# Batch 0 of a block-attention and mixture-of-experts kernel in halves of eight heads, its maxima turned on the chip, router logits with tokens on partitions

### Which function is being tuned?

```python
scores = einsum('bhsd,bhjkd->bhsjk', q, kb) * SCALE       # key blocks of 32
scores = where(diag_mask, -inf, scores)
w = softmax(scores, axis=-1)                              # within each key block
w = w * include                                           # blocks up to the query's own
out = einsum('bhsjk,bhjkd->bhsd', w, vb) / (sum(w) + 1e-6)
x = x + out_merged @ Wo.T
...
logits = layernorm(x) @ router_gate.T
topk_scores, topk_idx = top_k(softmax(logits), 2)         # renormalised to sum 1
h = up * silu(gate)                                       # per token and chosen expert
x = x + sum over the two experts of score * (h @ expert_down[e])
```

### What does the change do?

Batch 0 runs its query and key projections, splits, stores and stack loads in two halves of eight heads. Its maxima are split per half and transposed head by head, so that a copy on ScalarE (`mc`) puts them straight into the query stack without DRAM; the other batches still use `mT` and `mS`. The maxima's parts are laid out by token tile in all batches, so `ms` has twice as many instructions of half the size. The router's product has tokens on partitions (eight matmuls of 16 columns), and a copy and an add on VectorE take the place of `lS` and `lt`. The order lists of all engines and the list of PSUM banks are rewritten; the second clearing of a value buffer (`z0.1`) moves behind the first two layer norms on GpSimd.

```diff
-    xres0 w0.0 xload1 w0.1-2 xload2 w0.3 qP0 w0.4 kP0 w0.5 xload3 w0.6 stack0 qP1 kP1 w0.7-8 xload4 stack1
-    w0.9-10 mS0 qP2 kP2 xload5 w0.11-12 mS1 xload6 stack2 qP3 xres1 kP3 mS2 stack3 xload7 qP4 xres2 kP4 stack4
...
+    xres0 xload1 w0.0-2 xload2 w0.3 qP0.0 kP0.0 qP0.1 kP0.1 w0.4 stack0.0 xload3 stack0.1 qP1 kP1 w0.5-6 stack1
+    qP2 kP2 xload4 stack2 mS1 w0.7 qP3 kP3 xres1 mS2 xload5 stack3 w0.8-10 xres2 w0.11 xload6 qP4 kP4 mS3 stack4
+    w0.12 dx0.0-1 xres3 xload7 qP5 kP5 mS4 stack5 dx1.0-1 xres4 qP6 kP6 mS5 stack6 dx2.0-1 xres5 qP7 kP7 mS6
...
-    w0.0-1 xS0 w0.2 qS0 w0.3 kS0 w0.4 vS0 xS1 w0.5-6 kS1 qS1 vS1 xS2 w0.7-8 kS2 qS2 w0.9-10 mS0 w0.11-12 ex0.0-2
-    w0.13-14 ex0.3-4 mS1 ex0.5-7 xS3 vS2 ex1.0 oS0 qS3 ex1.1 kS3 x2S0 ex1.2 lS0 ex1.3-5 top0 ex1.6 mS2 ex1.7 sS0
...
+    w0.0-1 xS0 w0.2 kS0.0 w0.3 qS0.0 kS0.1 qS0.1 vS0 xS1 w0.4-5 qS1 kS1 w0.6 vS1 xS2 qS2 mc0.0-1 ex0.0-1 kS2
+    w0.7 ex0.2 w0.8 mc0.2 ex0.3 mc0.3 ex0.4-7 mS1 xS3 vS2 qS3 kS3 oS0 w0.9 ex1.0-3 mS2 x2S0 ex1.4-6 top0 ex1.7
+    sS0 vS3 ex2.0 th0.0-1 bS0.0-1 w0.10 th0.2 oS1 th0.3 hs0.0-1 th0.4 bS0.2 hs0.2 w0.11 hs0.3 th0.5 bS0.3 w0.12
...
-    z0.0-1 ln0 ln1 qP0 kP0 ln2 qP1 kP1 ln3 ms0 qP2 kP2 ln4 ms1 ln5 ln6 qP3 res0 kP3 ms2 top0 hp0.0-1 hl0.0-1 qP4
...
+    z0.0 ln0 ln1 z0.1 qP0.0 kP0.0 qP0.1 kP0.1 ln2 qP1 kP1 ms0.0 ms0.1 qP2 ln3 kP2 ms1 ln4 qP3 kP3 ms2 res0 top0
+    hp0.0-1 hl0.0-1 hp0.2-3 hl0.2-3 res1 ln5 hp0.4 hl0.4 hp0.5-6 qP4 hl0.5-6 hp0.7 kP4 hl0.7 ms3 top1 hp1.0-1
...
-    ln0 w0.0 nx0 w0.1 xS0 w0.2 ln1 qS0 nx1 w0.3 kS0 w0.4 ln2 xS1 w0.5 nx2 w0.6 qS1 kS1 ln3 xS2 w0.7-8 nx3
-    am0.0-7 ln4 qS2 kS2 w0.9-10 nx4 w0.11 am1.0-7 w0.12 ln5 o0.0-3 nx5 o0.4-7 xS3 w0.13-14 ln6 oS0 qS3 o1.0 res0
-    am2.0-1 nm0 am2.2-3 kS3 am2.4 o1.1 x2S0 am2.5-6 o1.2 am2.7 tr0 o1.3 tp0 o1.4-7 xS4 nx6 gd0.0-2 qS4 gd0.3 oS1
...
+    ln0 nx0 w0.0-1 xS0 ln1 w0.2 nx1 w0.3 qS0.0 kS0.0 qS0.1 kS0.1 ln2 xS1 w0.4 nx2 w0.5 qS1 kS1 w0.6 xS2 am0.0-7
+    ln3 qS2 kS2 o0.0-1 nx3 o0.2 am1.0-7 o0.3-6 xS3 o0.7 ln4 qS3 w0.7 kS3 oS0 am2.0-7 res0 o1.0 nm0 o1.1 x2S0 nx4
+    o1.2 tr0 o1.3 tp0 o1.4-5 w0.8 o1.6-7 gd0.0 w0.9 gd0.1-2 oS1 gd0.3 w0.10 ln5 res1 am3.0 gd0.4 nm1 am3.1 xS4
...
-    xT0 q0 k0 v0 xT1 q1 k1 v1 xT2 q2 k2 xT3 A0.0-7 mT0 xT4 A1.0-7 B0.0-2 PV0.0-2 B0.3-4 mT1 PV0.3 B0.5-6 PV0.4
-    B0.7 PV0.5-7 v2 xT5 B1.0 oT0 q3 PV1.0 wo0 B1.1 A2.0 k3 A2.1 PV1.1 A2.2-3 x2T0 A2.4 B1.2 A2.5 PV1.2 A2.6 rt0
-    B1.3 A2.7 lt0 B1.4 PV1.3 B1.5-6 PV1.4 mT2 PV1.5 B1.7 PV1.6 sT0 PV1.7 v3 sb0.0 gu0.0-1 sb0.1 gu0.2 q4 gu0.3
...
+    xT0 k0.0 q0.0 k0.1 q0.1 v0 xT1 q1 k1 v1 xT2 A0.0-7 q2 mh0.0-1 k2 B0.0-2 PV0.0-1 mh0.2 B0.3 PV0.2 mh0.3
+    B0.4-5 A1.0 PV0.3 A1.1-5 PV0.4 A1.6-7 PV0.5 B0.6-7 xT3 PV0.6-7 mT1 v2 q3 k3 oT0 A2.0-2 wo0 A2.3-7 B1.0-2
+    PV1.0-1 B1.3 mT2 PV1.2 x2T0 B1.4-5 PV1.3 rt0 B1.6-7 PV1.4-7 v3 sT0 B2.0 sb0.0 gu0.0-1 sb0.1 gu0.2-3 oT1
+    sb0.2 gu0.4 wo1 gu0.5 A3.0 sb0.3 gu0.6 A3.1 xT4 A3.2 gu0.7 q4 B2.1 k4 A3.3 x2T1 PV2.0 A3.4 B2.2 A3.5 PV2.1
...
-SHARED = ("oT", "dn", "wo", "xT", "q", "k", "x2T", "rt", "lt", "sT", "sb", "gu", "mT", "v")
-PER = {"gu": 8, "sb": 4}
+SHARED = ("oT", "dn", "wo", "xT", "q", "k", "x2T", "rt", "sT", "sb", "gu", "mT", "mh", "v")
+PER = {"gu": 8, "sb": 4, "mh": 4}
 
+def made(b, n, half):
+
+    return 2 * half + n + 1 if b == 0 else 2 * b + n + 3
+
+def halves(b, k):
+
+    return slice(k, k + 1) if b == 0 else slice(0, KT)
...
-        mpart = sb("mpart", [P, NPART, 16 * NH], BF16)
-        mrest = sb("mrest", [P, 16 * NH], F32)
+        mpart = sb("mpart", [P, TT, NPART, NBLK * NH], BF16)
+        mrest = sb("mrest", [P, TT, NBLK * NH], F32)
...
-        lparts = sb("lparts", [2 * NE, S], F32)
+        logit_l = sb("logit_l", [P, TT, NE], F32)
...
                 if stage in ("qP", "kP"):
-                    sp.wait_ge(low_done, at(b, 2, n + 1))
+                    sp.wait_ge(low_done, made(b, n, k))
...
+                    h = halves(b, k)
+                    sp.dma_start(parts_d[b % 2, n, h].rearrange("t p d h s -> (d h) (t p) s"),
+                                 parts[:, n, h, :, :].rearrange("q t p s -> q (t p) s"))                        .then_inc(first_parts_stored if b == 0 and k == 0 else parts_stored, 16)
                 if stage == "stack":
-                    sp.wait_ge(parts_stored, at(b, 16 * 2, 16 * 2))
+                    if b == 0 and k == 0:
+                        sp.wait_ge(first_parts_stored, 32)
+                    else:
+                        sp.wait_ge(parts_stored, at(b, 32, 32))
...
+                    h = halves(b, k)
+                    count_t = h.stop - h.start
                     for n, first, part, count in STACK_LOADS:
-                        src = parts_d[b % 2, n, :, part:part + count].rearrange("t p d h s -> (p d) t (h s)")
-                        dst = (QS, KS)[n][b % 2][HD * first:HD * (first + count), :, :].rearrange("r (t h) s -> r t (h s)", t=KT)
-                        sp.dma_start(dst, src).then_inc(stack_loaded[b % 2], 16)
+                        src = parts_d[b % 2, n, h, part:part + count].rearrange("t p d h s -> (p d) t (h s)")
+                        dst = (QS, KS)[n][b % 2][HD * first:HD * (first + count), 8 * h.start:8 * h.stop, :]\
+                            .rearrange("r (t h) s -> r t (h s)", t=count_t)
+                        sp.dma_start(dst, src).then_inc(first_stack_loaded if b == 0 and k == 0 else stack_loaded[b % 2], 16)
                 if stage == "mS":
...
+                if stage == "mc":
+
+                    bank = bank_of("mh", b, k)[:, :].bitcast(BF16)
+                    act.wait_ge(ready["mh"], k + 1)
+                    nc.scalar.copy(QS[0][DOT_ROWS:STACK, 4 * k:4 * k + 4, :],
+                                   bank[0:MAX_ROWS, :].rearrange("r (h s) -> r h s", h=4)).then_inc(drained["mh"], 1)
...
-                if stage == "lS":
-                    bank = bank_of("rt", b)
-                    act.wait_ge(ready["rt"], at(b, 1, 1))
-                    wait(act, ready["lt"], at(b, 1))
-                    nc.scalar.copy(lparts[:, :], bank[0:2 * NE, 0:S]).then_inc(drained["rt"], 1)
...
                 if stage == "ms":
-                    m = nmax[:, :, :].rearrange("p c h -> p (c h)")
-                    pool.wait_ge(a_max, at(b, NH, NH))
-                    wait(pool, ready["mT"], at(b, 1))
-                    nc.gpsimd.tensor_copy(mpart[:, 0, :], m).then_inc(m_high, 1)
-                    pool.wait_ge(m_high, at(b, 1, 1))
-                    nc.gpsimd.tensor_tensor(mrest[:, :], m, mpart[:, 0, :], ALU.subtract).then_inc(m_rest, 1)
-                    pool.wait_ge(m_rest, at(b, 1, 1))
-                    nc.gpsimd.tensor_copy(mpart[:, 1, :], mrest[:, :]).then_inc(m_mid, 1)
-                    pool.wait_ge(m_mid, at(b, 1, 1))
-                    nc.gpsimd.tensor_tensor(mpart[:, 2, :], mrest[:, :], mpart[:, 1, :], ALU.subtract)\
+                    made_m = k + 1 if b == 0 else b + 2
+                    heads = slice(8 * k, 8 * k + 8) if b == 0 else slice(0, NH)
+
+                    def of_heads(v):
+                        return v.rearrange("p t (c h) -> p t c h", h=NH)[:, :, :, heads]
+
+                    m = nmax[:, :, heads].rearrange("p (t c) h -> p t c h", t=TT)
+                    high, mid, low = (of_heads(mpart[:, :, n, :]) for n in range(NPART))
+                    r = of_heads(mrest[:, :, :])
+                    pool.wait_ge(a_max, 8 * (k + 1) if b == 0 else at(b, NH, NH))
+                    if b == 1:
+                        pool.wait_ge(ready["mh"], 4)
+                    if b > 1:
+                        pool.wait_ge(ready["mT"], b - 1)
+                    for t in range(TT):
+                        last = nc.gpsimd.tensor_copy(high[:, t], m[:, t])
+                    last.then_inc(m_high, 1)
+                    pool.wait_ge(m_high, made_m)
+                    for t in range(TT):
+                        last = nc.gpsimd.tensor_tensor(r[:, t], m[:, t], high[:, t], ALU.subtract)
+                    last.then_inc(m_rest, 1)
+                    pool.wait_ge(m_rest, made_m)
+                    for t in range(TT):
+                        last = nc.gpsimd.tensor_copy(mid[:, t], r[:, t])
+                    last.then_inc(m_mid, 1)
+                    pool.wait_ge(m_mid, made_m)
+                    for t in range(TT):
+                        last = nc.gpsimd.tensor_tensor(low[:, t], r[:, t], mid[:, t], ALU.subtract)
+                    last.then_inc(m_low, 1)
                 if stage == "top":
                     pool.wait_ge(score_done, at(b, 1, 1))
...
                 if stage == "tr":
-                    bank = bank_of("lt", b)
-                    dve.wait_ge(ready["lt"], at(b, 1, 1))
-                    nc.vector.tensor_copy(logit[:, :, :], bank[:, 0:TT * NE].rearrange("p (t e) -> p t e", t=TT))\
-                        .then_inc(drained["lt"], 1)
-                    dve.wait_ge(drained["lt"], at(b, 1, 1))
```

(153 more changed lines are left out.)

69 lines of the change are left out of this document (14 added, 55 removed), and 12 rows, old and new, of the table BANKS.

### What does the profiler show before the change?

The page is one execution under the profiler, slowest core; times in us unless marked ns, Lnnn a source line. Parts: engine busy times, 40 slices in busy tenths (PEclk is TensorE's granted clock), DMA queues, the critical chain, the costliest instruction groups (busy, mean ns, idle before and its releaser), DMA issues.

```text
span 447.6 us, 10045 instructions
## 1 busy us (share of the span) xinstructions
PE 407.4 (91%) x3624; PEld 379.6 (85%) x3624; DVE 315.3 (70%) x872; ACT 183.6 (41%) x409; POOL 167.6 (37%) x274
## 2 busy tenths in 40 slices
PE   0667289979999999999999999999999999999797
PEld 0656279868999998999999999999999999999696
DVE  3664689959969786798479855987399757846242
ACT  3551125414554433643644454442543255334141
POOL 6540602113175303831444226431443065036154
PEclk9996669989999999999999999999999999999889
DMA  8589942931680193017320572019100100000000
GB/s 195 165 207 233 169 137 60 150 76 37 109 138 17 35 156 107 1 37 118 74 70 1 100 115 70 15 44 149 46 25 1 37 23 26 2 1 24 25 1 23
DMA packets 30380, 33.81 MB, mean 76 GB/s; under 512 B 2596, under 2 KB 25124, under 8 KB 30140
## 3 DMA queue, kind: packets, MB, share of 16 engines
...
## 4 chain that ended last, share of the span: by engine, by line
PE 83%; DVE 6%; POOL 4%; DMA 3%; issue 2%; ACT 1%; SPq 1%; DVEq 0%; POOLq 0%
PE bank L712 44%; PE bank L815 17%; DVE nmax L606 3%; PE bank L800 3%; PE bank L778 3%; DMA KS<-parts_d 3%; PE bank L855 2%; PE bank L747 2%; PE bank L803 1%; PE bank L781 1%; PE bank L802 1%; PE bank L780 1%; PE bank L779 1%; PE bank L801 1%; POOL VB L483 1%
## 5 line engine op out<-in xcount | busy, mean ns | idle before, releaser
L815 PE MATMUL bank<-VB,PT 128*128 128x68 f32 x768 | 94.6, 275 | 0.4 <-issue 0.4
L815 PEld LDWEIGHTS bank<-VB,PT 128*128 128x128 f32 x768 | 90.2, 192 | 1.2 <-issue 0.6
L438 ACT ACTIVATE PT<-bank 128x384 f32<-128x384 f32 x128 | 55.5, 489 | 64.8 <-PE bank L803 50.0
L540 POOL TENSOR_TENSOR hid<-gsil,ups 128x256 f32<-128x256 f32 x64 | 46.9, 738 | 85.8 <-DVE ups L696 85.2
L712 PE MATMUL bank<-x_h,wgu_h 128*128 128x256 f32 x256 | 76.7, 300 | 0.0
L606 DVE TENSOR_REDUCE nmax<-bank 128x12 f32<-128x384 f32 x128 | 64.0, 552 | 15.1 <-PE bank L781 15.0
L712 PE MATMUL bank<-x_l,wgu_h 128*128 128x256 f32 x256 | 73.4, 287 | 0.0
L712 PE MATMUL bank<-x_h,wgu_l 128*128 128x256 f32 x256 | 73.3, 286 | 0.0
L694 DVE SCALAR_TENSOR_TENSOR gsil<-th,bank 128x256 f32<-128x256 f32 x64 | 26.8, 418 | 51.8 <-ACT th L466 50.7
L712 PEld LDWEIGHTS bank<-x_h,wgu_h 128*128 128x128 f32 x256 | 49.9, 195 | 6.9 <-issue 6.7
L617 DVE TENSOR_TENSOR oblk<-bank,linv 128x192 f32<-128x192 f32 x128 | 54.1, 501 | 2.2
(11 more groups left out here) (120 smaller groups left out, 944.7 us busy)
## 6 DMA issues: line engine op xcount, KB each, us to landing
...
```

What stands on the lines that cost most here:

```text
L438: nc.scalar.activation(PT[k % 2][:, h % 2, :], bank_of("B", b, h)[:, 0:SC], ACT.Exp, scale=SCALE)\
L540: nc.gpsimd.tensor_tensor(hid[k % 2][:, :], gsil[k % 2][:, :], ups[k % 2][:, :], ALU.mult)\
L815: last = pe.matmul(o[:, dst:dst + PW], PT[k % 2][:, n, src:src + P], v[:, t, 2 * k + n, :], start=True, stop=True)
```

### What were the times without the change?

| what | value |
|---|---|
| time, median of 3 runs | 447.69 us (445.48 to 452.79) |
| the profiled execution's own time | 449.41 us |
| its span | 447.6 us |
| TensorE busy (PE) | 407.4 us, 91% |
| VectorE, ScalarE, GpSimd busy | 315.3, 183.6, 167.6 us |
| mean granted TensorE clock | 0.962 |
| TensorE busy in each 10 us from 0 to 60 us | 0.31, 8.44, 4.96, 5.66, 7.00, 3.73 us |
| VectorE busy from 40 to 120 us | 9.90, 4.84, 9.51, 9.32 (10 us each), 14.44, 19.32 us (20 us each) |

### Faster or slower?

The edit saved 3.8% of the run time.

The changed kernel takes 431.05 us (median of 4 runs, 425.85 to 437.61) against 446.77 us of the kernel before in the same comparison: a ratio of 0.9619, 95% interval 0.9498 to 0.9739.

The account below looks back on a forecast made before the run. The prediction took TensorE to bound the kernel: 448 us, less 15 of idle time and 3 of slow clock, plus 3 for transposes, gives 433 us, range 421 to 446.

Parts of the forecast that it names:

- TensorE's 40 idle us: Whole kernel: time can only come out of TensorE's 40 idle us, about 30 before 60 us; idle falls by 15 us.
- 3 us of slow clock: Before 60 us, where the clock granted to TensorE drops to a half: 3 us of slow-clock time goes.
- the second scores would start near 45 us instead of 65: Pipeline fill: second scores, which wait for maxima to go through DRAM and back, start near 45 us instead of 65.
- moving the second clear out of the front brings 2 us: Front, on GpSimd: the second value-buffer clear leaves, about 3 us, of which the weight split gives back one.
- half stacks are loaded by about 30 us instead of 39: Pipeline fill: half stacks for the first score matmul should be loaded by about 30 us instead of 39.
- transfers fill the queues from 40 to 120 us: From 40 to 120 us stacks and weights fill the transfer queues, so not all of the earlier start reaches the end.
- the router's shorter chain is hidden by full TensorE queues: Router, every batch: eight short matmuls cost about the same as the two stages (0.47 and 0.54 us); shorter chain hidden.
- 26 more transposes cost about 3 us: TensorE: 26 more transposes add about 3 us.
- a new order might open stalls in the middle: Strongest way to be slower: 2 us stalls per batch in the gapless stretch, fill held by transfers; about 460 us; slower 0.08.
- the first links of the fill: Start of the fill chain: second clear leaves the front (about 3 us, one given back), half stacks loaded by about 30.

### Why the time came out as forecast, and which steps towards it failed

The prediction was 433 us, faster, and the kernel takes 431.05 us, a ratio of 0.9619. **The main cause is that batch 0's maxima no longer go through DRAM, so that its second scores can stand ahead of batch 1's first ones.** With this alone added to the new order, the second scores of batch 0 start at 51.16 us instead of 62.55, TensorE's idle time from 40 to 60 us falls from 5.4 to 0.4 us, and the ratio to the kernel before falls from 0.9939 to 0.9757, with intervals that lie apart. With this alone taken from the finished change, the ratio rises from 0.9619 to 0.9788, with intervals that overlap a little. Both ways it is worth 1.7 to 1.8% of the time before, about 8 us: the largest part of the gain, a little under half of it. The trip and the place of batch 1's scores were changed together in every run. Put back into the finished change, they start the second scores 12.7 us later, at 60.44 us; the trip alone makes about 10 of these, an estimate from the trace, where the load of the maxima had landed by 57.5 us against a start at 47.74 without it.

What each part is worth, with the new order in all rows but the first (three or four executions behind each ratio, ten behind the second row's):

| maxima on the chip | new router | halves | ratio to the kernel before | 95% interval |
|---|---|---|---|---|
| kernel before | kernel before | kernel before | 1 | |
| no | no | no | 0.9939 | 0.9899 to 0.9979 |
| yes | no | no | 0.9757 | 0.9684 to 0.9830 |
| yes | no | yes | 0.9710 | 0.9627 to 0.9794 |
| no | yes | yes | 0.9788 | 0.9699 to 0.9878 |
| yes | yes | no | 0.9607 | 0.9537 to 0.9677 |
| yes | yes | yes | 0.9619 | 0.9498 to 0.9739 |

- **That the time could only come out of TensorE's 40 idle us, with 3 us of slow clock set against 3 us of new transposes: right for the larger part.** Of the 19.3 us between the profiled spans, 11.0 are idle time and 8.3 busy time. The prediction had 15 and, on balance, nothing. Where TensorE was idle for 6.3 of the 10 us from 50 to 60 us the granted clock was 0.50, which is 1.2 GHz, and with that gap filled it is 1.00, which is 2.4. The Trainium skill, "TensorE: Matmul & The Clock Gate", "Part 1: The HAM clock gate", says that an idle array runs at 1.2 GHz and a busy one at 2.4; these two rows agree. Weighting each stretch's busy time by the share of the clock that was not granted gives 11.1 us before and 5.9 after, an estimate from the rows by stretch; the slow clock thus accounts for about 5 of the 8.3 us. The new router product takes 1.8 us less of TensorE than the two old ones (8.22 us against 5.22 and 4.83), where the prediction had them equal. The rest was not traced.
- **That the second scores would start near 45 us instead of 65: right within 3 us,** at 47.74, but the old wait was read wrongly. The prediction had the second scores waiting for the maxima's way through DRAM. In the kernel before they start at 64.75 us without a wait: the load of the maxima was issued at 56.62 us, and the last signal of its landing comes at 59.95. TensorE's list put batch 4's tokens and batch 1's first scores ahead of them, and TensorE's waits between 40 and 60 us were these, for the split maxima and for batch 4's normalised tokens:

```profile
50.88 0.80 PE L788 MATMUL bank<-tables_b,mpart 128*128 128x128 bf16 x6 [3.88 <-POOL mpart L520]
...
57.07 1.08 PE L747 MATMUL bank<-cst,xn 128*128 128x128 f32 x4 [5.39 <-DVE xn L568]
```

  The trip cost time through the order that was built around it. What followed from the earlier second scores, and the prediction did not have, is that their end releases batch 0's stack buffers: batch 2's loads are issued at 66.59 us instead of 77.30, and its first scores start at 79.70 instead of 93.41.
- **That moving the second clear out of the front brings 2 us: wrong, it brought 0.1.** The first transposes start at 6.57 us instead of 9.69, but the first projection at 12.14 instead of 12.27. The second weight chunk is the limit: its high part is made at 9.57 us instead of 7.18, behind its load. The next batch's input, asked for at 6.45 us instead of 9.57, took 8.29 us to land and came at 14.74; in the kernel before it was there by 13.72. So asking 3.1 us earlier did not bring it earlier; that the first weight loads were in its way is likely, but no run tests it.
- **That half stacks are loaded by about 30 us instead of 39: wrong.** They came at 34.9 and 39.6 us. The splits of batch 0 stood behind the second batch's normalisation on VectorE, which waited for that input, and started at 20.3 us; then eighteen stack loads of 0.42 us of issue each, with one input load between them, went out one after the other from 26.66 us. With the halves undone the first scores started at 38.49, but the second scores, which come behind all sixteen heads, only 1.4 us later, and the time was the same within the noise (0.9607 against 0.9619).
- **That transfers fill the queues from 40 to 120 us: only to 60.** In the kernel before, the DMA engines' busy share is 0.88 from 40 to 60 us, 0.36 from 60 to 80 and 0.48 from 80 to 120.
- **That the router's shorter chain is hidden by full TensorE queues: wrong at the end.** There the last batch has too little other work. With the old router alone put back the stretch from the turning of the last tokens to the end takes 34.5 us instead of 31.9: 1.0 us of longer chain, and 1.5 us because the 24 matmuls behind a gap of 1.4 us ran at a mean granted clock of 0.62. The second part is not the router's in every execution: in the kernel that has the old router and only the maxima on the chip, the same gap is followed by a clock of 1.00. The ratios put the router at 0.9 to 1.5%, 4 to 7 us, with overlapping intervals; the traces show 1.0 us at the end, 1.8 us of shorter products, and the slow clock where it falls, and what there is beyond that stays open.
- **That 26 more transposes cost about 3 us: on the high side.** The 32 that turn batch 0's maxima take 1.03, 0.58 and 0.58 us on TensorE, 2.2 us in all; 26/32 of that is 1.8 us.
- **That a new order might open stalls in the middle: it did not.** From 200 to 300 us TensorE is busy throughout, and the order lists alone gave 0.6%.

The total came out close partly by luck. Idle time fell by 4 us less than forecast, and the first links of the fill gave nothing; busy time fell by 8.3 us where the sum had no change. The turning on the chip gave about what it was thought to give. The end of the kernel gave 4.5 us that were not in the sum: 1.8 come with the new order (34.6 us with all three mechanisms undone, against 36.4) and 2.6 with the new router, part of them through the clock.
